# A projection and a feed-forward result that stay in their PSUM banks through norm and residual

## The chip, the cores and the metric

The kernel runs on all 8 cores of one Trainium2 chip. Every core works through four of the 32 sequences by itself, with no exchange between cores. A core has five instruction queues: TensorE (PE in the rows), VectorE (DVE), ScalarE (ACT), GpSimd (POOL) and SyncE (SP, which here only issues DMAs). TensorE writes its products into PSUM, eight banks of 128 x 512 float32; everything else lies in SBUF. The metric is the device time in microseconds (us) of the slowest core, median of several runs.

## The reference

The input is 32 sequences of 256 tokens with 128 features. The computation is one residual block around an mLSTM and one around a two-layer transformer with local attention:

```python
x = x + layernorm(mlstm(layernorm(x)))
x = x + layernorm(ffn_block(layernorm(x)))      # two layers

# the end of mlstm: hs is [tokens, 512]
mu, var = mean(hs), var(hs)
hn = (hs - mu) * rsqrt(var + 1e-5) * ln_g + ln_b
out = hn @ W_out.T                              # [tokens, 128]

# the end of each transformer layer
h = a * gelu(g)
x = x + h @ w2 + b2                             # [tokens, 128]
```

All tensors are float32. The change touches what happens to `out` (its normalisation, and the sum with `x`), and to the result of the second layer, `x + h @ w2 + b2` (its normalisation, and the sum with `x`).

## The kernel before, in words

A sequence is held as two tiles of 128 tokens by 128 features (`NT` = 2), so a tensor of one sequence is 128 x 256. Each sequence b has its own SBUF tiles: `x_in` (the input and later the residual stream), `stream` (its left part is called `straight`), `nrm` (a scratch tile for normalised values), `stats`, `mv` (mean and variance), `rstd`, `shift`.

The work of a sequence is cut into named stages, 25 for the mLSTM, 31 or 33 for a layer. The table `SLOTS` gives, for every stage and sequence, a slot on each of the five engines; an engine runs its stages in the order of the slots, all four sequences mixed. A second table, `BANKS`, gives for each claim of a PSUM bank by TensorE, in TensorE's order, the digit of the bank. A claim waits until the last user of the bank has given it free (`use.free`), so how long VectorE or ScalarE holds a bank decides when TensorE may write it again. There are 331 claims. Neither table is worked out at run time.

These stages matter here, all on VectorE, in the order in which they act on one sequence:

- `mlstm_project` (`project_out`, L1245): the product with `W_out` was made with the raw `hs`, and the norm of `hs` is put in afterwards. VectorE first makes `nrm = out_sums * shift - out_bias` (L1249, two instructions, one per tile), waits for the bank of the product, makes `nrm = bank * rstd - nrm` (L1255, two), gives the bank free, and takes the statistics of `nrm` (L1121 and L1125).
- GpSimd turns the variance into `rstd` (L821 and L822).
- `mlstm_residual` (L1262): `normalise` (L1134, two instructions, `nrm` in place), `x_in = nrm + x_in` (L1264), and statistics of `x_in`.
- `mlstm_out`: normalises `x_in` into `straight` (L1134). SyncE then moves rows of `straight` by one token with three DMAs (`stream<-stream`), and TensorE turns the result (`layer_in`, L434).
- `mlp_down` (`mlp_residual`, L1323): `straight = bank + straight` (L1325), and the bank is free.
- `final_stats` and `final` (L1335): statistics of `straight`, `normalise` in place (L1134), `straight = straight + x_in` (L1337), and SyncE stores it.

Stages that stand beside these in VectorE's queue and come up below: `weights0` to `weights2` multiply decays into mLSTM scores (L1218 and L1225, bank and SBUF in, SBUF out); `query` and `key` make the rotary products (`rotary_product`, L1277, bank and table in; behind a key also the sums of squares, L1280) and give the bank free at L1283; `scores` takes row maxima (L1290); `probs` copies turned probabilities out of a bank (L1295); `heads_out` divides and gates (L1235 to L1237). GpSimd adds the halves of a rotary product (L874), scales queries and keys (`norms`, L881) and the probabilities (`scaled`, L889).

## Time and profile before

| | us |
|---|---|
| median of 3 runs | 288.15 (287.18 to 289.57) |
| the profiled execution, its own time | 287.95 |
| its span on the slowest core (core 1) | 286.1 |
| spans of the eight cores | 282.4 to 286.1 |
| TensorE busy on core 1 | 250.3 (87%) |
| VectorE | 202.5 (71%) |
| ScalarE | 192.0 (67%) |
| GpSimd | 172.6 (60%) |

The profiled execution is 0.20 us below the median, and 1.85 us of it lie outside the span of core 1. The profile covers the span from the first to the last instruction. TensorE's granted clock was 0.977 of 2.4 GHz as a mean over core 1's span. In the rows, "busy" is the time in which an engine ran instructions of that group, and a bracket behind a row says how long the engine stood idle before it and what ended the wait. A line number belongs to the kernel before.

### The profile page before, as it was taken

How to read it: one execution, taken by the hardware profiler on the slowest of the kernel's cores; microseconds unless marked ns; L12 is line 12 of the kernel's file. 1: busy time of each engine (PE TensorE's matmuls, PEld its weight loads, DVE VectorE, ACT ScalarE, POOL GpSimd, SP SyncE). 2: the span in 40 equal slices, each digit the busy share in tenths (PEclk: the TensorE clock that was granted, in tenths of full speed). 3: DMA queues.
4: the chain of work that ended last, by engine and by line, in shares of the span. 5: the costliest groups of instructions: out<-in, count | busy, mean ns of one | idle time of the engine just before them, and what ended most of it. 6: DMA issues, size and time to landing. Idle time of an engine off the chain costs nothing.

```text
span 286.1 us, 6813 instructions; the slowest of 8 cores (282.4 to 286.1 us)
## 1 busy us (share of the span) xinstructions
PE 250.3 (87%) x2488; PEld 186.5 (65%) x2488; DVE 202.5 (71%) x452; ACT 192.0 (67%) x581; POOL 172.6 (60%) x224
## 2 busy tenths in 40 slices
PE   0779999899979969889869999989998989899991
PEld 0349585877856516558855876758656856698891
DVE  4387735388877998779896845789589358556585
ACT  1076389636642618699789889867999988794330
POOL 4678152836773268989937732886759548952212
PEclk9998899999979988999999999999999999999997
DMA  6980000000000002110000000200020000100001
GB/s 116 318 303 28 0 1 3 2 0 2 9 3 9 2 0 64 23 39 2 10 11 19 21 18 3 46 11 0 21 58 19 11 0 21 32 9 11 10 21 55
DMA packets 9859, 9.56 MB, mean 33 GB/s; under 512 B 5729, under 2 KB 7777, under 8 KB 9698
## 3 DMA queue, kind: packets, MB, share of 16 engines
q1 hardware_dynamic: 9538, 8.57, 11.7%
q10 hardware_dynamic: 288, 0.56, 0.5%
q8 instruction: 20, 0.33, 0.5%
q14 instruction: 13, 0.11, 0.1%
HBM read 5.45 MB, written 0.52 MB: 21 GB/s over the span
## 4 chain that ended last, share of the span: by engine, by line
DVE 33%; PE 31%; DMA 8%; issue 8%; POOL 7%; ACT 6%; SPq 6%; DVEq 1%; POOLq 0%; ACTq 0%
DVE prod L1277 8%; DMA stream<-stream 5%; PE bank L562 5%; SPq L732 5%; DVE nrm L1134 3%; DMA x_in<-x 3%; PE bank L457 3%; DVE stats L1121 3%; PE bank L498 3%; PE bank L469 3%; PE bank L627 2%; PE bank L628 2%; PE bank L604 2%; POOL work L889 2%; PE bank L639 2%
## 5 line engine op out<-in xcount | busy, mean ns | idle before, releaser
L874 POOL TENSOR_TENSOR rotr<-prod 128x512 f32<-128x512 f32 x32 | 40.8, 1274 | 20.8 <-DVEq L1284 17.9
L562 PE MATMUL bank<-wqkv_sb,sT 128*128 128x512 f32 x96 | 47.5, 620 | 4.8 <-DVEq L1283 2.4
L1041 ACT ACTIVATE work<-bank,nbias 128x128 f32<-128x128 f32 x128 | 45.4, 397 | 2.1 <-DVE nbias L1290 1.9
L889 POOL TENSOR_TENSOR work<-work,rden 128x512 f32<-128x512 f32 x32 | 32.8, 1045 | 19.3 <-DVE rden L1303 15.3
L1277 DVE TENSOR_TENSOR prod<-bank,rot 128x1024 f32<-128x1024 f32 x32 | 39.0, 1218 | 7.1 <-ACT sqr L1013 3.6
L881 POOL TENSOR_TENSOR rotr<-rotr,rs 128x1024 f32<-128x1024 f32 x16 | 30.4, 1905 | 5.9 <-ACT rs L1024 4.4
L562 PEld LDWEIGHTS bank<-wqkv_sb,sT 128*128 128x128 f32 x96 | 16.9, 194 | 22.0 <-issue 12.1
L1041 ACT ACTIVATION_READ_ACCUMULATOR work<-bank,nbias 128x1 f32 x128 | 30.3, 237 | 0.0
L821 POOL TENSOR_SCALAR veps<-mv 128x2 f32<-128x2 f32 x24 | 5.4, 226 | 35.7 <-DVEq L1128 35.7
L1290 DVE TENSOR_REDUCE nbias<-bank 128x4 f32<-128x512 f32 x32 | 20.7, 684 | 6.4 <-PE bank L593 5.1
L1013 ACT ACTIVATE sqr<-bank 128x512 f32<-128x512 f32 x32 | 18.6, 611 | 1.8 <-PE bank L562 1.5
L1280 DVE TENSOR_REDUCE ss<-sqr 128x16 f32<-128x1024 f32 x16 | 19.3, 1208 | 0.0
L457 PE MATMUL bank<-nT,mw 128*128 128x256 f32 x64 | 18.7, 446 | 0.2 <-DMA mw<-mlstm_w_in 0.2
L822 POOL TENSOR_TENSOR rstd<-veps,minus_half 128x2 f32<-128x2 f32 x24 | 17.3, 722 | 2.0
L1218 DVE TENSOR_TENSOR work<-bank,work 128x512 f32<-128x512 f32 x16 | 10.0, 684 | 11.8 <-PE bank L498 7.6
L571 PE MATMUL bank<-ident,rotr 128*128 128x128 f32 x128 | 17.1, 277 | 1.4 <-POOL rotr L881 1.0
L604 PE MATMUL bank<-ident,work 128*128 128x128 f32 x128 | 17.5, 275 | 0.6 <-POOL work L889 0.6
L571 PEld LDWEIGHTS bank<-ident,rotr 128*128 128x128 f32 x128 | 14.1, 141 | 4.6 <-issue 2.1
L469 PE MATMUL bank<-mw,nT 128*128 128x512 f32 x32 | 16.4, 614 | 0.6 <-DVE work L1218 0.6
L593 PE MATMUL bank<-kT,qT 64*64 64x128 f32 (+1 forms) x512 | 16.8, 258 | 0.0
L604 PEld LDWEIGHTS bank<-ident,work 128*128 128x128 f32 x128 | 14.5, 141 | 3.4 <-issue 1.6
L981 ACT ACTIVATE work<-bank,src_bias 128x256 f32<-128x256 f32 x32 | 16.2, 506 | 0.4 <-DVEq L1212 0.3
(152 smaller groups left out, 628.3 us busy)
## 6 DMA issues: line engine op xcount, KB each, us to landing
work<-v SPq DMA_DIRECT2D x16, 128.0 KB, 2.3
wqkv_sb<-wqkv_in SPq DMA_DIRECT2D x1, 1536.0 KB, 12.6
stream<-stream SPq DMA_DIRECT2D x16, 56.0 KB, 2.0
work<-w_in SPq DMA_DIRECT2D x1, 682.0 KB, 8.4
x_in<-x SPq DMA_DIRECT2D x4, 128.0 KB, 9.0
mw<-mlstm_w_in ACTq DMA_DIRECT2D x1, 512.0 KB, 8.3
mw<-mlstm_w_in SPq DMA_DIRECT2D x1, 512.0 KB, 8.0
wo_sb<-wo_in SPq DMA_DIRECT2D x1, 512.0 KB, 11.8
```

The costliest lines, as they stand in the source:

```text
L457: last = T.matmul(use.tile[:, e * SEQ:(e + 1) * SEQ], w[:, p2 * P:(p2 + 1) * P], nT[b][:, :], start=True, stop=True)
L469: last = T.matmul(use.tile[:, :], nT[b][:, t * P:(t + 1) * P], w, start=True, stop=not gate)
L562: T.matmul(use.tile[:, :], sT[b][:, t * P:(t + 1) * P], wqkv_sb[:, l - 1, w * HD:(w + 1) * HD], start=True, stop=True))
L571: last = T.transpose(use.tile[:, k * P:(k + 1) * P], flat[:, k * P:(k + 1) * P], ident[:, :])
L604: last = T.transpose(use.tile[:, j * P:(j + 1) * P], probs[b][k][:, h, :], ident[:, :])
L874: link(g.tensor_tensor(added, straight_on, crossed[:, :, ::-1, :], ALU.add))
L881: g.tensor_tensor(qk, qk, flat.unsqueeze(2).broadcast_to([P, 2 * H, D]), ALU.mult)\
L889: g.tensor_tensor(part, part, rsum[b][:, t, e:H:2].unsqueeze(2).broadcast_to([P, 4, P]), ALU.mult)\
L1041: ins = A.activation(probs[b][t][:, h, :], use.tile[:, j * P:(j + 1) * P], ACT.Exp, bias=nbias[b][:, t, h:h + 1], accum_out=rsum[b][:, t, ...
L1277: V.tensor_tensor(prod[w][:, :, :, :], src, tab, ALU.mult).then_inc(v_step.sem, 1)
L1280: V.tensor_reduce(ss[b][:, t, :, :], sq_tile[b, l, t][:, :, :, :], axis=AXX, op=ALU.add)\
L1290: V.tensor_reduce(nbias[b][:, t, slice(i, H, 2)], tile[:, :].rearrange("p (h t) -> p h t", h=4), axis=AXX, op=ALU.max, negate=True).then_i ...
```

## The change

Three things are edited by hand and one by table.

1. `project_out` now waits for the bank first. Its first pair of instructions is `bank = bank * rstd + out_bias`, its second `bank = out_sums * shift + bank`, both written into the bank; `out_sums` is stored with its sign turned for that. The statistics are taken from the bank.
2. `mlstm_residual` normalises in the bank and adds from it: `x_in = bank + x_in`. Only then is the bank free.
3. For the second layer, `mlp_residual` writes `bank = bank + straight` and keeps the bank. `final_stats` reads it, `final` normalises in it and writes `straight = bank + x_in`; the bank is given free behind that. The signal for the store is given by VectorE's queue after it has waited for the last add, where before the add carried it.
4. `SLOTS` and `BANKS` are new. On TensorE 146 of 245 stages stand at another position, on ScalarE 145 of 225, on VectorE 112 of 223, on GpSimd 48 of 123, on SyncE 9 of 36; most move by one to three places. The number of instructions stays the same on every engine.

```diff
@@ mlstm stages and one place of BANKS (the rest of both tables likewise) @@
-        "mlstm_project": (( 56,  49, 109,  67), None, ( 40,  37,  85,  50), ( 30,  26,  65,  39), None),
+        "mlstm_project": (( 56,  50, 107,  70), None, ( 40,  37,  83,  53), ( 31,  27,  64,  41), None),
...
+                def result(use):
+                    return use.tile[:, 0:SEQ].rearrange("p (t c) -> p t c", t=NT)
+
...
-                    V.tensor_copy(out_sums[:, :], wait_full(use)[:, 0:C]).then_inc(use.free, 1)
+
+                    V.tensor_scalar(out_sums[:, :], wait_full(use)[:, 0:C], -1.0, None, ALU.mult).then_inc(use.free, 1)
...
                     use = made[b, l, "project"][0]
                     dve.wait_ge(rstd_ready[b].sem, rstd_ready[b].next())
+                    wait_full(use)
                     for t in range(NT):
-                        V.scalar_tensor_tensor(nrm[b][:, t, :], out_sums[:, :], shift[b][:, t:t + 1], out_bias[:, :], ALU.mult, ALU.subtract)\
-                         .then_inc(v_step.sem, 1)
+                        V.scalar_tensor_tensor(result(use)[:, t, :], result(use)[:, t, :], rstd[b][:, t:t + 1], out_bias[:, :],
+                                               ALU.mult, ALU.add).then_inc(v_step.sem, 1)
                         v_step.next()
-                    wait_full(use)
                     dve.wait_ge(v_step.sem, v_step.seen)
                     for t in range(NT):
-                        V.scalar_tensor_tensor(nrm[b][:, t, :], use.tile[:, t * C:(t + 1) * C], rstd[b][:, t:t + 1], nrm[b][:, t, :],
-                                               ALU.mult, ALU.subtract).then_inc(v_step.sem, 1)
+                        V.scalar_tensor_tensor(result(use)[:, t, :], out_sums[:, :], shift[b][:, t:t + 1], result(use)[:, t, :],
+                                               ALU.mult, ALU.add).then_inc(v_step.sem, 1)
                         v_step.next()
                     dve.wait_ge(v_step.sem, v_step.seen)
+                    stats_of(b, result(use))
+
+                def mlstm_residual(b, l):
+                    use = made[b, l, "project"][0]
+                    normalise(b, result(use), result(use))
+                    link(V.tensor_tensor(x_in[b][:, :, :], result(use), x_in[b][:, :, :], ALU.add))
                     dve.sem_inc(use.free, 1)
-                    stats_of(b, nrm[b])
-
-                def mlstm_residual(b, l):
-                    normalise(b, nrm[b], nrm[b])
-                    link(V.tensor_tensor(x_in[b][:, :, :], nrm[b][:, :, :], x_in[b][:, :, :], ALU.add))
                     stats_of(b, x_in[b])
...
                     use = made[b, l, "down"][0]
+                    if l == DEPTH:
+                        link(V.tensor_tensor(result(use), wait_full(use)[:, 0:SEQ].rearrange("p (t c) -> p t c", t=NT),
+                                             straight[b], ALU.add))
+                        return
...
                 def final(b, l):
-                    normalise(b, straight[b], straight[b])
-                    V.tensor_tensor(straight[b], straight[b], x_in[b][:, :, :], ALU.add).then_inc(y_ready[b].sem, 1)
+                    use = made[b, l, "down"][0]
+                    normalise(b, result(use), result(use))
+                    link(V.tensor_tensor(straight[b], result(use), x_in[b][:, :, :], ALU.add))
+                    dve.sem_inc(y_ready[b].sem, 1)
+                    dve.sem_inc(use.free, 1)
```

How the table moves the stages is seen best in the queues themselves. The digit behind `nrm`, `x_in` or `stats` is the sequence, that behind `bank` the bank.

VectorE, the projection of sequence 3 and its residual, in the kernel before:

```order
L1249 SCALAR_TENSOR_TENSOR nrm3<-out_sums,shift3,out_bias 128x128 x2
L1255 SCALAR_TENSOR_TENSOR nrm3<-bank7,rstd3,nrm3 128x128 x2
L1121 BN_STATS stats3<-nrm3 128x6 x2
L1125 BN_AGGR mv3<-stats3 128x2 x2
L1218 TENSOR_TENSOR work2<-bank6,work2 128x2x256
L1218 TENSOR_TENSOR work2<-bank2,work2 128x2x256
L1218 TENSOR_TENSOR work2<-bank4,work2 128x2x256
L1218 TENSOR_TENSOR work2<-bank0,work2 128x2x256
L1277 TENSOR_TENSOR prod1<-bank7,rot 128x1024
L1280 TENSOR_REDUCE ss1<-sqr0 128x16
L1225 TENSOR_TENSOR work2<-bank1,work2 128x4x128
L1225 TENSOR_TENSOR work2<-bank3,work2 128x4x128
```

The same place with the change, on to the end of the residual:

```order
L1254 SCALAR_TENSOR_TENSOR bank1<-bank1,rstd3,out_bias 128x128 x2
L1259 SCALAR_TENSOR_TENSOR bank1<-out_sums,shift3,bank1 128x128 x2
L1124 BN_STATS stats3<-bank1 128x6 x2
L1128 BN_AGGR mv3<-stats3 128x2 x2
L1229 TENSOR_TENSOR work2<-bank0,work2 128x4x128
L1229 TENSOR_TENSOR work2<-bank5,work2 128x4x128
L1137 TENSOR_SCALAR bank1<-bank1,mv3,rstd3 128x128 x2
L1268 TENSOR_TENSOR x_in3<-bank1,x_in3 128x256
L1124 BN_STATS stats3<-x_in3 128x6 x2
L1128 BN_AGGR mv3<-stats3 128x2 x2
```

Before, a further rotary product stood between the last row shown and the residual; now the `weights0` and `weights1` products and a key's rotary product have gone ahead of the projection, and only `weights2` stands between it and its residual.

VectorE, the projection of sequence 2 and its residual, before:

```order
L1249 SCALAR_TENSOR_TENSOR nrm2<-out_sums,shift2,out_bias 128x128 x2
L1255 SCALAR_TENSOR_TENSOR nrm2<-bank2,rstd2,nrm2 128x128 x2
L1121 BN_STATS stats2<-nrm2 128x6 x2
L1125 BN_AGGR mv2<-stats2 128x2 x2
L1307 TENSOR_TENSOR stream1<-bank6,stream1 128x2x128
L1303 RECIPROCAL rden0<-rden0 128x8
L1134 TENSOR_SCALAR nrm2<-nrm2,mv2,rstd2 128x128 x2
L1264 TENSOR_TENSOR x_in2<-nrm2,x_in2 128x256
```

and with the change:

```order
L1254 SCALAR_TENSOR_TENSOR bank3<-bank3,rstd2,out_bias 128x128 x2
L1259 SCALAR_TENSOR_TENSOR bank3<-out_sums,shift2,bank3 128x128 x2
L1124 BN_STATS stats2<-bank3 128x6 x2
L1128 BN_AGGR mv2<-stats2 128x2 x2
L1300 COPY kT1<-bank4 128x4x128
L1308 RECIPROCAL rden0<-rden0 128x8
L1137 TENSOR_SCALAR bank3<-bank3,mv2,rstd2 128x128 x2
L1268 TENSOR_TENSOR x_in2<-bank3,x_in2 128x256
```

The length of the piece is about the same; a copy of probabilities has taken the place of an attention residual.

TensorE with the change, where bank 3 is written again after the projection of sequence 2. The projection itself stands 45 rows further up:

```order
L604 MATMUL bank5<-ident,work0 128x128 x4
L604 MATMUL bank4<-ident,work0 128x128 x4
L552 MATMUL bank7<-wo_sb,qT1 128x128 x8
L616 MATMUL bank2<-qT0,v0 64x128 x8
L571 MATMUL bank3<-ident,rotr1 128x128 x4
L571 MATMUL bank5<-ident,rotr1 128x128 x4
```

Between the projection and this claim lie 11 claims of other banks, where before there were 6. For sequences 1, 0 and 3 it is 12, 14 and 12 claims where it was 8, 6 and 7.

## Rows read from the trace of the kernel before

**Rows 1.** The page, busy time of each engine on core 1.
```profile
PE 250.3 (87%) x2488; PEld 186.5 (65%) x2488; DVE 202.5 (71%) x452; ACT 192.0 (67%) x581; POOL 172.6 (60%) x224
```

**Rows 2.** Busy time by stretch of 20 us; clock, DMA share and GB/s last.
```profile
100.00:120.00 20.00, 15.89 (x148) 8.88 (x147) 18.09 (x32) 10.43 (x31) 15.73 (x16) 0.91 0.14 31
120.00:140.00 20.00, 18.75 (x210) 14.19 (x210) 15.85 (x31) 19.27 (x79) 17.95 (x21) 1.00 0.07 15
140.00:160.00 20.00, 16.30 (x181) 12.03 (x180) 16.56 (x30) 16.16 (x53) 13.50 (x15) 1.00 0.07 14
```

**Rows 3.** VectorE's groups by form: count, busy us, mean ns of one, idle before.
```profile
L1134 DVE TENSOR_SCALAR nrm<-stream,mv,rstd 128x128 f32<-128x128 f32 x16 | 7.3, 496 | 3.4 <-POOL rstd L822 3.0 <-DVE prod L1277 0.2 <-DVE mv L1125 0.2
L1134 DVE TENSOR_SCALAR nrm<-nrm,mv,rstd 128x128 f32<-128x128 f32 x8 | 6.2, 819 | 0.8 <-DVE qT L1237 0.2 <-DVE prod L1277 0.2 <-POOL rstd L822 0.2
L1249 DVE SCALAR_TENSOR_TENSOR nrm<-out_sums,shift,out_bias 128x128 f32<-128x128 f32 x8 | 4.2, 561 | 0.7 <-DVE prod L1277 0.3 <-DVE qT L1237 0.3
L1264 DVE TENSOR_TENSOR x_in<-nrm,x_in 128x256 f32<-128x256 f32 x4 | 4.0, 1006 | 0.1
L1325 DVE TENSOR_TENSOR stream<-bank,stream 128x256 f32<-128x256 f32 x8 | 3.4, 421 | 3.7 <-PE bank L640 3.3
L1255 DVE SCALAR_TENSOR_TENSOR nrm<-bank,rstd,nrm 128x128 f32<-128x128 f32 x8 | 2.4, 347 | 0.4
L1134 DVE TENSOR_SCALAR stream<-stream,mv,rstd 128x128 f32<-128x128 f32 x8 | 2.4, 341 | 0.2 <-DVE mv L1125 0.2
L1171 DVE COPY out_bias<-bank 128x128 f32<-128x128 f32 x1 | 0.3, 278 | 0.0
L1290 DVE TENSOR_REDUCE nbias<-bank 128x4 f32<-128x512 f32 x32 | 20.7, 684 | 6.4 <-PE bank L593 5.1 <-DVE stream L1307 0.2 <-DVE prod L1277 0.2
L1121 DVE BATCH_NORM_STATS2 stats<-qT 128x6 f32<-128x512 f32 x8 | 5.1, 684 | 1.0 <-POOL qT L860 0.7
```

**Rows 4.** Instructions of VectorE in order of time: start, duration, instruction.
```profile
88.48 1.66 DVE L1249 SCALAR_TENSOR_TENSOR nrm<-out_sums,shift,out_bias 128x128 f32<-128x128 f32 x2 [0.26 <-DVE prod L1277]
99.31 1.59 DVE L1134 TENSOR_SCALAR nrm<-nrm,mv,rstd 128x128 f32<-128x128 f32 x2 [0.25 <-DVE prod L1277]
100.94 2.01 DVE L1264 TENSOR_TENSOR x_in<-nrm,x_in 128x256 f32<-128x256 f32 x1
136.40 0.85 DVE L1249 SCALAR_TENSOR_TENSOR nrm<-out_sums,shift,out_bias 128x128 f32<-128x128 f32 x2
140.16 2.92 DVE L1134 TENSOR_SCALAR nrm<-nrm,mv,rstd 128x128 f32<-128x128 f32 x2 [0.20 <-POOL rstd L822]
143.12 1.16 DVE L1264 TENSOR_TENSOR x_in<-nrm,x_in 128x256 f32<-128x256 f32 x1
```

**Rows 5.** GpSimd in order of time, around the same places.
```profile
99.30 1.27 POOL L874 TENSOR_TENSOR rotr<-prod 128x512 f32<-128x512 f32 x1 [2.18 <-DVEq L1284]
100.74 1.92 POOL L881 TENSOR_TENSOR rotr<-rotr,rs 128x1024 f32<-128x1024 f32 x1 [0.18 <-POOL rotr L874]
140.10 1.90 POOL L881 TENSOR_TENSOR rotr<-rotr,rs 128x1024 f32<-128x1024 f32 x1
141.96 2.04 POOL L889 TENSOR_TENSOR work<-work,rden 128x512 f32<-128x512 f32 x2
```

**Rows 6.** TensorE in order of time, with the idle time before each.
```profile
92.74 1.12 PE L469 MATMUL bank<-mw,nT 128*128 128x512 f32 x2 [0.57 <-DVE work L1218]
105.31 1.96 PE L562 MATMUL bank<-wqkv_sb,sT 128*128 128x512 f32 x2 [2.45 <-DVEq L1283]
107.73 2.53 PE L562 MATMUL bank<-wqkv_sb,sT 128*128 128x512 f32 x4 [0.46 <-DVEq L1238]
134.53 2.05 PE L552 MATMUL bank<-w_out,kT 128*128 128x128 f32 x16
147.68 1.09 PE L616 MATMUL bank<-qT,v 128*64 128x128 f32 x16 [1.76 <-DVE qT L1295]
150.51 0.41 PE L434 MATMUL bank<-ident,stream 128*128 128x128 f32 x2 [0.75 <-DMA stream<-stream]
```

More of the change, by code:

```diff
@@ L43 @@
         "picks": (None, None, None, (  1,), None),
-        "masks": (None, None, None, (  5,), None),
-        "scale_weights": (None, (  6,), None, (  6,), None),
+        "masks": (None, None, None, (  4,), None),
+        "scale_weights": (None, (  7,), None, (  6,), None),
         "scale_tables": (None, None, None, (  7,), None),
@@ L110 @@
-    2: {
-        "layer_in": ((154, 144, 198, 176), (130, 118, 179, 151), None, None, None),
[22 rows of a table removed]
-        "residual": ((219, 203, 228, 221), None, (187, 176, 198, 190), None, ( 29,  28,  31,  30)),
-        "shifted": (None, None, (191, 179, 202, 195), (116, 113, 118, 117), None),
-        "shifted_norm": (None, None, (194, 183, 205, 197), None, None),
-        "mlp_in": ((227, 218, 238, 229), (212, 205, 219, 213), None, None, None),
[3 rows of a table removed]
-        "mlp_down": ((243, 233, 244, 239), None, (217, 203, 219, 211), None, None),
-        "final_stats": (None, None, (218, 204, 220, 212), (121, 119, 122, 120), None),
-        "final": (None, None, (221, 207, 222, 216), None, ( 33,  32,  35,  34)),
+        "x_stats": (None, None, (  0,   2,   5,   3), (  0,   2,   5,   3), None),
@@ new lines @@
+        "x_norm": (None, None, (  1,   8,  11,  10), None, None),
+        "x_turn": ((  0,  12,  13,  14), (  0,   8,   9,  10), None, None, None),
+        "gates": ((  1,  15,  16,  17), (  2,  12,  22,  19), (  4,  15,  16,  17), None, None),
+        "split": (None, None, (  6, None, None, None), (None,  10,  14,  12), None),
+        "heads_q": ((  2,  24,  61,  37), (  1,  15,  34,  23), None, None, None),
+        "gate_bias": ((  3,  20,  19,  22), None, (  7,  18,  19,  21), None, None),
@@ new lines @@
+        "heads_k": ((  7,  25,  64,  40), (  5,  16,  37,  26), None, None, None),
+        "heads_v": ((  4,  21,  52,  18), (  3,  13,  30,  11), None, None, None),
+        "heads_o": (( 41,  27,  73,  55), ( 27,  18,  43,  33), None, None, None),
[9 rows of a table added]
+        "outputs_stats": (None, None, ( 38,  29,  72,  47), ( 28,  22,  56,  37), None),
+        "outputs0": (( 51,  38, 103,  62), ( 29,  24,  75,  35), None, None, None),
+        "outputs1": (( 53,  42, 104,  68), ( 31,  28,  76,  40), None, None, None),
@@ new lines @@
+        "mlstm_project": (( 56,  50, 107,  70), None, ( 40,  37,  83,  53), ( 31,  27,  64,  41), None),
+        "mlstm_residual": (None, None, ( 46,  39,  86,  55), ( 36,  30,  66,  42), None),
+        "mlstm_out": (None, None, ( 48,  41,  92,  58), None, (  1,   0,  10,   2)),
+    },
+    1: {
+        "layer_in": (( 71,  63, 119,  87), ( 42,  36,  92,  52), None, None, None),
[22 rows of a table added]
+        "residual": ((132, 113, 164, 153), None, (105,  91, 135, 127), None, ( 13,   9,  19,  18)),
+        "shifted": (None, None, (110,  95, 142, 130), ( 78,  70,  94,  86), None),
+        "shifted_norm": (None, None, (113,  98, 145, 132), None, None),
+        "mlp_in": ((139, 123, 186, 163), (114,  96, 166, 140), None, None, None),
[3 rows of a table added]
+        "mlp_down": ((148, 138, 194, 171), None, (123, 114, 163, 143), None, ( 15,  14,  25,  20)),
+    },
@@ new lines @@
+    2: {
+        "layer_in": ((154, 144, 199, 175), (130, 118, 180, 152), None, None, None),
[22 rows of a table added]
+        "residual": ((218, 203, 229, 219), None, (187, 178, 199, 189), None, ( 29,  26,  31,  30)),
+        "shifted": (None, None, (191, 181, 203, 194), (116, 113, 118, 117), None),
+        "shifted_norm": (None, None, (195, 183, 206, 196), None, None),
+        "mlp_in": ((234, 220, 238, 228), (217, 205, 219, 211), None, None, None),
[3 rows of a table added]
+        "mlp_down": ((243, 233, 244, 235), None, (217, 204, 219, 207), None, None),
+        "final_stats": (None, None, (218, 205, 220, 208), (121, 119, 122, 120), None),
+        "final": (None, None, (221, 210, 222, 213), None, ( 33,  32,  35,  34)),
@@ L1327, in mlp_residual @@
                     dve.sem_inc(use.free, 1)
-                    if l == 1:
-                        dve.sem_inc(res_ready[b].sem, 1)
+                    dve.sem_inc(res_ready[b].sem, 1)
                 def x_stats(b, l):
```

31 lines of the change are left out of this document (5 added, 26 removed), and 116 rows, old and new, of the table SLOTS.

## The prediction

> **What bounds the kernel now.** I read the busy table first. TensorE is busy 250.3 of 286.1 us, VectorE 202.5 [rows 1]: no engine is full, so the end is set by TensorE's work and by the places where it stands idle for somebody. The stretches say where [rows 2]. From 100 to 120 us TensorE has only 15.89 of 20 us of work while VectorE has 18.09, so there VectorE leads. From 120 to 140 us ScalarE (19.27), TensorE (18.75) and GpSimd (17.95) are all nearly full. From 140 to 160 us TensorE falls to 16.30 again. Those of the mLSTM's touched operations that cost most stand between 88 and 145 us [rows 4], those of the last layer at the very end.
>
> Then VectorE's groups [rows 3]. Here the reader is to look at mean durations of one shape. An in-place normalisation of a 128x128 tile costs 819 ns in the mLSTM part (`nrm<-nrm`), but 341 ns in the last layer (`stream<-stream`), with the same instruction and shape. The add `x_in<-nrm,x_in` costs 1006 ns, while the add of the same size that takes one input from a bank costs 421. `nrm<-out_sums,shift,out_bias` costs 561, its neighbour that reads a bank 347. The dear ones have all tensor inputs in SBUF; those that read a bank are not dear anywhere.
>
> The order of time shows why [rows 4, 5]. VectorE's pair at 99.31 us lasts 1.59 us and the add at 100.94 lasts 2.01; GpSimd runs from 99.30 to 100.57 and from 100.74 to 102.66 us. The pair at 140.16 lasts 2.92 us and ends at 143.08; GpSimd runs L881 from 140.10 to 142.00, then L889 from 141.96 on, two instructions of about 1.02 us each. The add at 143.12 lasts 1.16 us and ends at 144.28, as GpSimd's second L889 has ended at 144.00. VectorE's instruction is held for as long as a GpSimd instruction in SBUF runs that started before it. This is a stall inside the instruction, so it stands in the busy time and in no wait.
>
> Last, TensorE's idle places [rows 6]. It waits 0.57 us at 92.74 for `weights` products that stand behind the 1.66 us pair of 88.48; 2.45 us at 105.31 for a bank that a rotary product behind the residual gives free; 0.46 at 107.73 for head outputs behind both; 1.76 at 147.68 for a copy behind the residual of sequence 2; and 0.75 at 150.51 for rows of `stream` that are moved after that residual. Together 5.99 us.
>
> **The change, part by part.**
>
> *Operands into the bank.* Per sequence of the mLSTM, two instructions of 561 ns, two of 819 and one of 1006 no longer have both tensor inputs in SBUF, or an in-place tile there. For a tensor_scalar that reads and writes a bank, and for any VectorE write into a bank, no row exists. The lower end is the plain copy out of a bank, 278 ns [rows 3]; the upper end is 421 ns, the bank-reading add with twice the elements; I take 347, the same shape with a bank input and one per-partition scalar. The statistics I leave at their price: over 512 columns a reduction from a bank and the statistics from SBUF both take 684 ns [rows 3]. The sum is 8 x (561 - 347) = 1.7 us, 8 x (819 - 347) = 3.8, 4 x (1006 - 421) = 2.3, and for the last layer 8 x (341 - 347) = 0: **7.8 us** less on VectorE. For the 32 instructions of 128x128 the ends are 32 x 0.074 = 2.4 us less gain and 32 x 0.069 = 2.2 us more, so 5.4 to 10.0.
>
> What the rows show against this is only the missing row: the in-place normalisation at 341 ns in SBUF has no bank twin. The Trainium skill, page "VectorE: DVE Perf Modes", section "Why PSUM operands drop a tier", speaks against the change: a float32 tensor_scalar with both sides in SBUF may run at two elements a cycle, with an operand in PSUM at one. By it each of the 16 normalising instructions would take an estimated 64 cycles of 0.96 GHz, 0.07 us, longer, and the sum would be 6.7 us instead of 7.8. No run here shows that yet.
>
> *What of it lies on the path.* A pair that is not held takes 2 x 0.30 us of busy time (2.4 us for 8 [rows 3]), an add 0.42. So in [rows 4] the held parts are 1.06 us at 88.48, 0.99 and 1.59 at 99.31 and 100.94, 0.25, 2.32 and 0.74 at 136.40, 140.16 and 143.12: 6.95 of the 7.8 us, each ahead of one of TensorE's waits. Ahead of the 0.57 stand 1.06; ahead of the 2.45 and the 0.46 another 2.58; ahead of the 1.76 and the 0.75 stand 3.31. Each is larger than the waits behind it (2.91 and 2.51 for the last two groups, the first of which also has the 1.06 for it). TensorE can thus win at most the 5.99 us of waits, not the 7.8. The 3.48 us of them before 110 us must still get through 120 to 140 us, where ScalarE and GpSimd are almost full [rows 2]. If ScalarE cannot start its work there earlier, nothing of it gets through and 2.51 are left. It was busy only 10.43 of 20 us just before, so a part will. Between 2.5 and 6.0 I take 4.2.
>
> *The wait for the bank comes first.* The first pair used to be done before the wait. For sequence 2 TensorE's product runs from 134.53 to 136.58 us [rows 6] and the pair started at 136.40 [rows 4]: VectorE would now stand for 0.2 us, with whatever is queued behind it, the copy of sequence 1 first. The other three I take as covered, and widen the end for them: 0 to 0.4 us, of which I take 0.2.
>
> *The bank is held longer.* For sequence 2 the residual ended at 144.28; less the 3.31 held it would end at 141.0, so the bank is full and not free for 141.0 - 136.6 = 4.4 us. The next claim of that bank now has 11 others before it. 331 claims in 286.1 us are 1.16 per us, so it comes some 9.5 us after. Cost nothing; the cover is the distance in claims, and without it TensorE would wait.
>
> *The last layer.* No row of GpSimd's holds these instructions up, 341 ns is the free price, and the add stays at 0.42. The signal to the store now follows the end of the add through the queue: 0 to 0.1 us.
>
> *The moved stages.* The residual of sequence 3 now comes with only two products of `weights2` behind its projection, so GpSimd's `rstd` has less cover. For the rest I know no price from the trace. What the move can alter most is who is held by GpSimd: the 16 `nrm<-stream` instructions stay in SBUF and cost 496 ns where 341 is free [rows 3], 2.5 us in all, which the new order may remove or double. I take 0 and keep -2.5 and +2.5.
>
> Sum: 4.2 - 0.2 = 4.0 us less. The profiled execution would take 287.95 - 4.0 = 283.95 us; it stands 0.2 below the median, so the median comes to **284.1 us**.
>
> **The rivals.**
>
> *The gain is taken back by other stalls (0.23).* The held time moves to instructions that stay in SBUF, or the full engines between 120 and 140 us let little through. For it: the 2.5 us just named and 17.95 us of GpSimd in 20. Against: GpSimd leaves 4.27 us open in the stretch before. 4.0 - 2.5 leaves 1.5, so 286.6 us, from 285.5 to 288.5.
>
> *The move brings as much again (0.15).* The new order also clears the 2.5 us that hold `nrm<-stream`, and the waits close behind them: 288.15 - 6.5 = 281.6 us, from 279.5 to 282.5.
>
> *Nothing is freed (0.05).* VectorE is held in the new form too, since `x_in`, `out_sums` and the per-partition scalars still come from SBUF. Against: 347 and 421 ns as means over eight instructions each, spread over the same stretches, with exactly such operands. Then 288 us.
>
> *Slower: TensorE runs out of banks (0.07).* Its place is the next claim of a projection's bank. It decides once the residual comes more than about 5 us later than worked out above (9.5 - 4.4), for instance when GpSimd has an L881 and a pair of L889 (1.90 + 2.04 us [rows 5]) and a rotary add (1.27) to do before `rstd`. What one wait for a bank costs is in the trace, 2.45 us [rows 6]. Late at three of the four sequences is 7.4 us, less the 4.0 won: 291.5 us, from 289.5 to 294. Against it speaks the distance, 11 to 14 claims where there were 6 to 8. The Trainium skill ("PSUM — Partial Sum Buffer", section "Summary: rules for kernel authors") asks to evacuate promptly; by that rule the long hold is this rival.
>
> **How the numbers follow.** My forecast gets the remaining 0.50. Its own range is 282.1 (all 6.0 us of waits) to 286.1 (2.5 less 0.4 and 0.1). A measurement of this kernel tells about 1% from no change, 2.9 us, so faster means below 285.3 and slower above 291.0. Faster: 0.43 of my 0.50, 0.15 and 0.02 of the first rival, 0.60. Slower: 0.05 of the last, and 0.01 for a move gone wrong, 0.06. The rest, 0.34, is no change. The range leaves out about 0.07 on either side, the better half of the second rival and the last one: 280.8 to 288.7 us.
>
> **What will show it.** The normalisation in the bank near 350 ns and not 819, the add near 421 and not 1006, with the smallest and the mean duration alike: the first step. TensorE's 2.45 us wait for L1283 and the 1.76 us for the copy gone or below 0.5: the second. VectorE's busy time near 194.7 us: the sum. Wrong it would be if these durations fall and the waits of TensorE sum to the same as before, if `nrm<-stream` rises above 600 ns, or if waits for the bank release behind the residual appear. Normalisation at 400 ns or above would speak for the tier.

## The result and the profile after

The changed kernel takes **285.7 us** as a median of 20 runs, the kernel before 288.3 us as a median of 20 on the same chip. The ratio is **0.991, 95% interval 0.988 to 0.993**, which is 2.7 us less. That is 1.6 us above the predicted 284.1 us and inside the range of 280.8 to 288.7 us.

In some runs of any of these kernels part of the cores get a lower TensorE clock and take longer, so the ratios and the times of the experiments leave those runs out, and beside them stands the **core median**, the median span of all single cores with a mean granted clock of 0.96 or more. It is 283.9 to 284.1 us for the kernel before and 281.0 us for the change.

The page of the kernel after, busy time of each engine, core 0 (span 283.4 us):

```profile
PE 251.4 (89%) x2484; PEld 187.1 (66%) x2488; DVE 196.6 (69%) x452; ACT 195.1 (69%) x583; POOL 172.6 (61%) x224
```

Against [rows 1] VectorE lost 5.9 us of busy time, where the prediction had 7.8 (194.7 us left). The other engines have nearly the same work, ScalarE 3.1 us more.

VectorE's groups by form: count, busy us, mean ns of one, then the idle time before them.

```profile
L1137 DVE TENSOR_SCALAR bank<-bank,mv,rstd 128x128 f32<-128x128 f32 x16 | 5.9, 412 | 1.3 <-POOL rstd L822 0.5 <-DVE mv L1128 0.3 <-DVE stream L1346 0.2
L1137 DVE TENSOR_SCALAR nrm<-stream,mv,rstd 128x128 f32<-128x128 f32 x16 | 5.8, 403 | 1.0 <-POOL rstd L822 0.4 <-DVE mv L1128 0.3 <-DVE prod L1282 0.2
L1137 DVE TENSOR_SCALAR stream<-x_in,mv,rstd 128x128 f32<-128x128 f32 x8 | 4.0, 546 | 0.6 <-DVE mv L1128 0.3 <-DVE stream L1312 0.2
L1259 DVE SCALAR_TENSOR_TENSOR bank<-out_sums,shift,bank 128x128 f32<-128x128 f32 x8 | 2.5, 353 | 0.1
L1254 DVE SCALAR_TENSOR_TENSOR bank<-bank,rstd,out_bias 128x128 f32<-128x128 f32 x8 | 2.5, 353 | 0.7 <-DVE qT L1241 0.3 <-PE bank L552 0.3
L1268 DVE TENSOR_TENSOR x_in<-bank,x_in 128x256 f32<-128x256 f32 x4 | 1.7, 424 | 0.1
```

The forms of [rows 3] and their heirs: the pair with all inputs in SBUF went from 561 to 353 ns, the mLSTM's normalisation from 819 to 412, the add from 1006 to 424. The normalisation of the last layer is in the first group too; it went up, from 341 to 412. Two groups that the change does not touch moved as well. `nrm<-stream` fell from 496 to 403, and `stream<-x_in` rose to 546 from this row of the kernel before:

```profile
L1134 DVE TENSOR_SCALAR stream<-x_in,mv,rstd 128x128 f32<-128x128 f32 x8 | 2.6, 366 | 0.3 <-DVE mv L1125 0.3
```

VectorE in order of time, at the place of [rows 4] where the 2.92 us pair was, and then GpSimd beside it:

```profile
133.08 0.74 DVE L1137 TENSOR_SCALAR bank<-bank,mv,rstd 128x128 f32<-128x128 f32 x2 [0.49 <-POOL rstd L822]
133.85 0.42 DVE L1268 TENSOR_TENSOR x_in<-bank,x_in 128x256 f32<-128x256 f32 x1
138.26 2.04 DVE L1137 TENSOR_SCALAR stream<-x_in,mv,rstd 128x128 f32<-128x128 f32 x2 [0.25 <-DVE stream L1312]
```

```profile
133.01 2.04 POOL L889 TENSOR_TENSOR work<-work,rden 128x512 f32<-128x512 f32 x2
...
138.17 2.04 POOL L889 TENSOR_TENSOR work<-work,rden 128x512 f32<-128x512 f32 x2
```

GpSimd starts the same pair of L889 twice. At 133.01 VectorE's pair in the bank starts 0.07 us behind it and takes 0.74 us. At 138.17 the pair from `x_in` to `stream`, which stays in SBUF on both sides, starts 0.09 us behind it and takes 2.04 us. The operation, the shape and GpSimd's work are the same; only where the tiles lie differs. The Trainium skill ("SBUF — State Buffer", section "Who interferes with whom") says of VectorE's two-port modes that whoever issues first gets the port pair that VectorE shares with GpSimd, and the other fully blocks; an instruction with at most one SBUF input outside these modes does not contend. The two pairs agree.

TensorE in order of time, where [rows 6] had its waits:

```profile
103.64 2.98 PE L562 MATMUL bank<-wqkv_sb,sT 128*128 128x512 f32 x6 [1.28 <-DVEq L1242]
107.14 1.07 PE L571 MATMUL bank<-ident,rotr 128*128 128x128 f32 x8 [0.29 <-DVEq L1288]
...
145.14 0.59 PE L434 MATMUL bank<-ident,stream 128*128 128x128 f32 x2 [1.87 <-DMA stream<-stream]
```

Waits of 0.57, 2.45, 0.46, 1.76 and 0.75 us stood here, 5.99 in all. Now 1.28, 0.29 and 1.87 stand here, 3.44 in all, so 2.55 us are gone.

The stretches, as in [rows 2]:

```profile
100.00:120.00 20.00, 18.18 (x162) 10.31 (x160) 17.60 (x32) 15.91 (x47) 17.26 (x20) 1.00 0.20 44
120.00:140.00 20.00, 17.76 (x258) 15.01 (x256) 17.80 (x36) 19.12 (x84) 18.73 (x19) 1.00 0.02 5
```

TensorE works 18.18 instead of 15.89 us from 100 to 120 us, and ScalarE 15.91 instead of 10.43. From 120 to 140 us ScalarE and GpSimd are as full as before (19.12 and 18.73), and TensorE has less there, 17.76 instead of 18.75. So ScalarE did start earlier. The new order alone gives part of this: in the kernel with only the tables exchanged, below, ScalarE has 13.31 us from 100 to 120 us.

So much fits the prediction. But the trace of one kernel can't say whether the new operands did it or the new order, as both came at once. That is what the experiments are for.

### The profile page after: what moved, and what is told of

It reads as the page before. It is cut to its first block, busy times and chain, and to the rows that moved or that the text cites. A ratio compares the mean times of both kernels' runs of the same rounds, so it can differ in the third digit from the quotient of the medians.

```text
span 283.4 us, 6811 instructions; the slowest of 8 cores (278.6 to 283.4 us)
## 1 busy us (share of the span) xinstructions
PE 251.4 (89%) x2484; PEld 187.1 (66%) x2488; DVE 196.6 (69%) x452; ACT 195.1 (69%) x583; POOL 172.6 (61%) x224
## 4 chain that ended last, share of the span: by engine, by line
PE 29%; DVE 25%; POOL 16%; ACT 8%; issue 8%; DMA 7%; SPq 5%; DVEq 1%; POOLq 0%
PE bank L562 6%; DVE prod L1282 5%; PE bank L552 5%; POOL rotr L874 4%; POOL rotr L881 4%; SPq L732 4%; DMA stream<-stream 4%; PE bank L469 4%; DMA x_in<-x 3%; ACT work L1041 3%; PE bank L498 3%; DVE stats L1124 3%; POOL work L889 3%; PE bank L604 2%; POOL qT L860 2%
## 5 line engine op out<-in xcount | busy, mean ns | idle before, releaser
L562 PE MATMUL bank<-wqkv_sb,sT 128*128 128x512 f32 x96 | 45.2, 608 | 1.4 <-DVEq L1242 1.3
L889 POOL TENSOR_TENSOR work<-work,rden 128x512 f32<-128x512 f32 x32 | 32.7, 1044 | 19.3 <-DVE rden L1308 13.4
L562 PEld LDWEIGHTS bank<-wqkv_sb,sT 128*128 128x128 f32 x96 | 17.3, 194 | 19.2 <-issue 14.1
L604 PE MATMUL bank<-ident,work 128*128 128x128 f32 x128 | 18.6, 285 | 1.4 <-POOL work L889 1.3
L604 PEld LDWEIGHTS bank<-ident,work 128*128 128x128 f32 x128 | 15.2, 147 | 5.2 <-POOL work L889 2.7
L469 PE MATMUL bank<-mw,nT 128*128 128x512 f32 x32 | 17.1, 639 | 0.2
L457 PE MATMUL bank<-nT,mw 128*128 128x256 f32 x64 | 16.9, 414 | 0.0
```

The lines of the kernel that those rows point to most:

```text
L469: last = T.matmul(use.tile[:, :], nT[b][:, t * P:(t + 1) * P], w, start=True, stop=not gate)
L562: T.matmul(use.tile[:, :], sT[b][:, t * P:(t + 1) * P], wqkv_sb[:, l - 1, w * HD:(w + 1) * HD], start=True, stop=True))
L604: last = T.transpose(use.tile[:, j * P:(j + 1) * P], probs[b][k][:, h, :], ident[:, :])
L889: g.tensor_tensor(part, part, rsum[b][:, t, e:H:2].unsqueeze(2).broadcast_to([P, 4, P]), ALU.mult)\
```

## The experiments

**The whole change again**, beside the parts.

> The change as it is, for comparison on the same chip with the three below. Both theories: ratio to the kernel before 0.990 as measured (0.988 to 0.993), 285.5 us.

Measured: 285.0 us, ratio 0.991 [0.988, 0.994]; VectorE busy 196.6 us. The result repeats.

**Only the tables.** The instructions of the kernel before, in the order of the kernel after.

```diff
@@ the kernel before @@
-        "mlstm_project": (( 56,  49, 109,  67), None, ( 40,  37,  85,  50), ( 30,  26,  65,  39), None),
+        "mlstm_project": (( 56,  50, 107,  70), None, ( 40,  37,  83,  53), ( 31,  27,  64,  41), None),
...  (all of SLOTS and BANKS from the kernel after)
```

> The kernel before, with SLOTS and BANKS of the change, so the old instructions in the new order. Theory 1 (the gain is VectorE's held time, the order alone brings little): 287 to 290 us, ratio 0.996 to 1.006, VectorE busy again near 201 us, normalisation in the mLSTM and the add of the residual held again in this order, with 3 us or more of held time in them. Theory 2 (the new order brings the gain, the bank form nothing that counts): 285 to 286 us, ratio about 0.991, whatever is held.

Measured: 286.3 us, ratio 0.994 [0.991, 0.997], 1.8 us less than before; core median 282.0. That lies between the two theories. VectorE's groups in this kernel:

```profile
L1134 DVE TENSOR_SCALAR nrm<-stream,mv,rstd 128x128 f32<-128x128 f32 x16 | 5.8, 404 | 1.0 <-POOL rstd L822 0.4 <-DVE mv L1125 0.3 <-DVE prod L1277 0.2
L1134 DVE TENSOR_SCALAR nrm<-nrm,mv,rstd 128x128 f32<-128x128 f32 x8 | 4.2, 573 | 0.7 <-POOL rstd L822 0.3 <-DVE qT L1237 0.2 <-DVE mv L1125 0.2
L1249 DVE SCALAR_TENSOR_TENSOR nrm<-out_sums,shift,out_bias 128x128 f32<-128x128 f32 x8 | 4.2, 563 | 0.4 <-DVE qT L1237 0.3
L1264 DVE TENSOR_TENSOR x_in<-nrm,x_in 128x256 f32<-128x256 f32 x4 | 1.7, 424 | 0.1
```

The order alone brings the add in SBUF from 1006 to 424 ns and the in-place normalisation from 819 to 573: 2.3 and 2.0 us of the held time that I had credited to the operands. It also brings `nrm<-stream` from 496 to 404, 1.5 us. In the new order VectorE is mostly elsewhere when GpSimd runs. What is left for the operands is 8 x (573 - 412) and 8 x (563 - 353), 3.0 us.

The place of [rows 4] with the 2.92 us pair is one where the operands still matter. VectorE and GpSimd, in this kernel:

```profile
136.35 2.06 DVE L1134 TENSOR_SCALAR nrm<-nrm,mv,rstd 128x128 f32<-128x128 f32 x2 [0.25 <-POOL rstd L822]
```

```profile
136.28 2.04 POOL L889 TENSOR_TENSOR work<-work,rden 128x512 f32<-128x512 f32 x2
```

This is the cleanest evidence for the mechanism. It is the same pair as that of 133.08 us in the kernel after, in the same order, and again 0.07 us behind GpSimd's pair of L889. In SBUF it takes 2.06 us, in the bank 0.74.

TensorE's 2.45 us wait is gone in this kernel as well, and one like the 1.28 us one is already there:

```profile
106.38 2.99 PE L562 MATMUL bank<-wqkv_sb,sT 128*128 128x512 f32 x6 [1.30 <-DVEq L1238]
...
141.90 1.09 PE L616 MATMUL bank<-qT,v 128*64 128x128 f32 x16 [1.08 <-DVE qT L1295]
```

At the places of [rows 6] stand 0.16, 1.30, 0.26, 1.08 and 1.46 us, 4.26 in all. Of the 2.55 us that the change took away there, 1.73 belong to the order and 0.82 to the operands, which end the 1.08 us wait for the copy behind the residual.

**Only the operands, in the old order.** The instructions of the kernel after, with the old `SLOTS`. The bank digits of the kernel before can't be used unchanged, as they would have TensorE claim a bank that the residual of sequence 3 has still to free; so 1, 6 and 7 are exchanged from claim 103 on.

```diff
@@ the kernel after @@
-        "mlstm_project": (( 56,  50, 107,  70), None, ( 40,  37,  83,  53), ( 31,  27,  64,  41), None),
+        "mlstm_project": (( 56,  49, 109,  67), None, ( 40,  37,  85,  50), ( 30,  26,  65,  39), None),
...  (all of SLOTS from the kernel before)
-    "5740231605237460235174203263265306517340634025021672723165401654723564071235640235710267413540627135",
+    "5713624056152401567324105106251672350410546170370261326732150436271504715630241567031250436072451360",
...
```

> The new instructions with SLOTS of the kernel before. In BANKS only digits 1, 6 and 7 trade places from claim 103 on, so that the bank of sequence 3's projection can stay held. Theory 1: the freed 7 us of VectorE less 0.55 us for the slower normalisation pay on the path as forecast, 2 to 3.5 us less: 285 to 286.5 us, ratio 0.988 to 0.994, and TensorE's 2.45 us wait for the rotary product's bank gone. Theory 2: 288 us, ratio 0.998 to 1.003. If banks held with only 7 to 9 claims of distance cost something (the bank rival), it is slower than the change: TensorE waits for a bank release behind a residual, 1 us or more in one place.

Measured: 295.5 us, ratio **1.026** [1.022, 1.031], 7.6 us slower than before; core median 291.8. Neither theory gave a slower kernel; the condition set beside them, held banks with only 7 to 9 claims of distance, did. TensorE in order of time:

```profile
71.02 1.16 PE L469 MATMUL bank<-mw,nT 128*128 128x512 f32 x2 [2.54 <-DVEq L1269]
84.78 0.44 PE L434 MATMUL bank<-ident,stream 128*128 128x128 f32 x2 [3.00 <-DVEq L1269]
100.43 2.07 PE L469 MATMUL bank<-mw,nT 128*128 128x512 f32 x2 [3.67 <-DVE work L1229]
```

L1269 is the release of the bank behind the residual. TensorE waits 2.54 and 3.00 us for it, and 1.4 us at a third place: 6.9 us together. VectorE's busy time is 197.1 us, as low as it should be. The operands free VectorE, and TensorE runs out of banks. The 3.67 us in the last row come from my exchange of digits: L469 waits for the bank of a `weights2` product of sequence 2, which it now claims 8 instead of 16 claims later. So this run leaves open whether the distance between claims or the old order of the stages costs the time.

**Near banks.** The kernel after, its order untouched, only digits of `BANKS` relabelled: the projection's bank is taken by the 6th claim behind it instead of the 12th to 15th, and no other bank is claimed sooner than in the change. In the kernel before it was the 7th to 9th.

```diff
@@ BANKS of the kernel after; the first new digit is the 86th @@
-    "0123456701234567034516724571246572415607342156073421650734126375401263754012637540132674013256742316",
+    "0123456701234567034516724571246572415607342156073421650734126375401263754012637540132574013265042315",
...
```

> The kernel after with its instructions and its order untouched; only the digits of BANKS are relabelled so that the bank of each mLSTM projection is claimed again 6 claims later, where the kernel after leaves 12 to 15. Theory 'distance' (the order table and the bank table together are what lets the projection stay in its bank): TensorE stands idle for the VectorE residual that gives the bank back, 1 to 3 us at each of two to four places, 287.5 to 294 us, ratio 1.00 to 1.02 against the kernel before. Rival 'order only' (the 2.5 and 3.0 us waits of the kernel with the old order came from the old order of the stages, not from the distance between claims): no idle time of TensorE is released by the mLSTM residual beyond 0.5 us in the sum, and the time is that of the change, 285.1 +- 0.8 us, ratio 0.988 to 0.994.

Measured: 298.3 us in a single run; the core median, of 16 spans, is 292.5 us, 11.5 us above the change. TensorE's waits on core 6, span 289.8 us (us in total, times, longest):

```profile
PE bank L457 <- DVEq L1269: 3.9, 1, 3.9
PE bank L585 <- DVEq L1269: 3.3, 1, 3.3
PE bank L483 <- DVEq L1269: 3.1, 1, 3.1
PE bank L562 <- DVEq L1269: 2.4, 1, 2.4
```

Four waits, one for each sequence, 12.7 us in all, with not one stage moved. "Distance" stands and "order only" has fallen. The time is above the 294 us at which I had ended that theory's range: all four residuals were late, and by 2.4 to 3.9 us where I had allowed 1 to 3.

**The last layer back in SBUF.** Everything else of the change stays.

```diff
@@ the kernel after @@
-                    if l == DEPTH:
-                        link(V.tensor_tensor(result(use), wait_full(use)[:, 0:SEQ].rearrange("p (t c) -> p t c", t=NT),
-                                             straight[b], ALU.add))
-                        return
...
-                    use = made[b, l, "down"][0]
-                    normalise(b, result(use), result(use))
-                    link(V.tensor_tensor(straight[b], result(use), x_in[b][:, :, :], ALU.add))
-                    dve.sem_inc(y_ready[b].sem, 1)
-                    dve.sem_inc(use.free, 1)
+                    normalise(b, straight[b], straight[b])
+                    V.tensor_tensor(straight[b], straight[b], x_in[b][:, :, :], ALU.add).then_inc(y_ready[b].sem, 1)
```

> The change, with the second layer's end put back to SBUF: its result leaves the bank, is normalised and summed in SBUF, and the add carries the store's signal again. Theory A (the tier: 410 ns in the bank against 341 in SBUF, and two pairs of it at the very end): 0.1 to 0.4 us faster than the change, normalisation 341 ns again, nothing else moved. Theory B (held time also threatens the last layer): as the change or slower, with one of these instructions above 500 ns.

> The version with the last layer's result in SBUF once more, beside a different set of runs. Theory 'the last layer's part of the change costs time': 283.8 to 285.0 us, ratio 0.983 to 0.988, below the change's 0.991, and the stretch from the end of the last BN_AGGR to the end of the last add is 2.2 to 2.3 us against 2.8 us. Rival 'the 0.6 us between them was chance': ratio 0.989 to 0.992.

Measured: 284.2 us, ratio **0.985** [0.981, 0.990], and again 0.987 [0.984, 0.991]; core medians 279.4 and 279.6, against 281.0 of the change. **This is the fastest version**, some 1.5 us ahead of the change. Theory A had the sign and named the dearer normalisation, but with 0.1 to 0.4 us it was too small. The end of VectorE's work, first in this version (core 3), then in the repeated change (core 0):

```profile
277.54 0.25 DVE L1128 BATCH_NORM_AGGREGATE mv<-stats 128x2 f32<-128x6 f32 x2
277.94 0.60 DVE L1137 TENSOR_SCALAR stream<-stream,mv,rstd 128x128 f32<-128x128 f32 x2 [0.15 <-DVE mv L1128]
278.57 0.42 DVE L1342 TENSOR_TENSOR stream<-stream,x_in 128x256 f32<-128x256 f32 x1
278.98 0.60 DVE L1137 TENSOR_SCALAR stream<-stream,mv,rstd 128x128 f32<-128x128 f32 x2
279.61 0.43 DVE L1342 TENSOR_TENSOR stream<-stream,x_in 128x256 f32<-128x256 f32 x1
```

```profile
279.81 0.25 DVE L1128 BATCH_NORM_AGGREGATE mv<-stats 128x2 f32<-128x6 f32 x2
280.20 0.74 DVE L1137 TENSOR_SCALAR bank<-bank,mv,rstd 128x128 f32<-128x128 f32 x2 [0.15 <-DVE mv L1128]
280.98 0.42 DVE L1346 TENSOR_TENSOR stream<-bank,x_in 128x256 f32<-128x256 f32 x1
281.65 0.74 DVE L1137 TENSOR_SCALAR bank<-bank,mv,rstd 128x128 f32<-128x128 f32 x2 [0.25 <-DVE stream L1346]
282.42 0.42 DVE L1346 TENSOR_TENSOR stream<-bank,x_in 128x256 f32<-128x256 f32 x1
```

From the end of the last aggregate to the end of the last add it is 2.25 us in SBUF and 2.78 us in the bank. GpSimd has nothing to run here, so the bank has nothing to save. Two differences are in the rows: each pair takes 0.74 instead of 0.60 us, and VectorE starts the second pair 0.25 us after the first add instead of right behind it, as it waits for the add's end and then gives two signals itself (the store's and the bank's).

**Signal and operands apart.** Two more kernels: the change with the store's signal on the add (built twice), and the SBUF version with the signal behind it. The first takes both signals out of VectorE's queue for the sequences 0, 2 and 3, whose banks nobody claims again. Sequence 1 ends first and its bank is claimed once more, so it keeps both.

```diff
@@ the kernel after; sequence 1, the first to end, keeps the old way @@
-                    link(V.tensor_tensor(straight[b], result(use), x_in[b][:, :, :], ALU.add))
-                    dve.sem_inc(y_ready[b].sem, 1)
-                    dve.sem_inc(use.free, 1)
+                    ins = V.tensor_tensor(straight[b], result(use), x_in[b][:, :, :], ALU.add)
+                    if b == 1:
+                        link(ins)
+                        dve.sem_inc(y_ready[b].sem, 1)
+                        dve.sem_inc(use.free, 1)
+                    else:
+                        ins.then_inc(y_ready[b].sem, 1)
@@ the version with the last layer in SBUF @@
-                    V.tensor_tensor(straight[b], straight[b], x_in[b][:, :, :], ALU.add).then_inc(y_ready[b].sem, 1)
+                    link(V.tensor_tensor(straight[b], straight[b], x_in[b][:, :, :], ALU.add))
+                    dve.sem_inc(y_ready[b].sem, 1)
```

> The change, with one difference in the last layer: for the sequences 0, 2 and 3 the add itself carries the signal that starts the store of the output, where the change gives it by an instruction behind the add. If the 0.25 us gap of VectorE between the two adds of the last sequence comes from that link, it goes, and the stretch from the last BN_AGGR to the end of the last add is 2.5 us where the change has 2.8 us; the whole time falls by 0 to 0.3 us, ratio 0.989 to 0.991. Rival: the gap stays, so it is the price of an add that reads a bank, and only the SBUF form (2.25 us) is free of it.

> The change with the signal on the add once more. Theory 'form and signal each cost their own part': half of the 1.5 us between the change and the SBUF version comes back, 284.3 to 285.0 us, ratio 0.986 to 0.989, stretch 2.45 us. Rival 'the bank form costs it all': ratio 0.990 to 0.992, as the change.

> The version with the last layer's result in SBUF, with one difference: the signal for the store is given behind the add, as in the change. Theory 'form and signal each cost their own part': the 0.25 us gap of VectorE ahead of the next pair appears here too, the stretch from the last BN_AGGR to the end of the last add is 2.5 us (2.25 + 0.25), and the cores take 0.5 to 0.9 us more than the version with the signal on the add: ratio 0.988 to 0.991. Rival 'the signal costs only beside a bank': the stretch stays at 2.25 us and the ratio at 0.985 to 0.988.

| last layer | signal | last aggregate to last add | first of the four last residuals to last add | core median | ratio |
|---|---|---|---|---|---|
| SBUF | on the add | 2.25 us | 13.39 us | 279.4 and 279.6 | 0.985, 0.987 |
| SBUF | behind it | 2.43 us | 14.04 us | 280.3 | 0.989 [0.985, 0.993] |
| bank | on the add | 2.45 and 2.44 us | 13.90 us | 280.3 and 280.6 | 0.988 [0.984, 0.992] (second run) |
| bank | two behind it (the change) | 2.78 us | 14.58 us | 281.0 | 0.991 |

The end of VectorE's work with the bank and the signal on the add (the second run of it):

```profile
278.14 0.74 DVE L1137 TENSOR_SCALAR bank<-bank,mv,rstd 128x128 f32<-128x128 f32 x2 [0.15 <-DVE mv L1128]
278.91 0.42 DVE L1346 TENSOR_TENSOR stream<-bank,x_in 128x256 f32<-128x256 f32 x1
279.25 0.73 DVE L1137 TENSOR_SCALAR bank<-bank,mv,rstd 128x128 f32<-128x128 f32 x2
```

The 0.25 us gap is gone. With SBUF and the signal behind the add it is there, with 0.15 us:

```profile
280.21 0.43 DVE L1342 TENSOR_TENSOR stream<-stream,x_in 128x256 f32<-128x256 f32 x1
280.79 0.60 DVE L1137 TENSOR_SCALAR stream<-stream,mv,rstd 128x128 f32<-128x128 f32 x2 [0.15 <-DVE stream L1342]
```

The ratios expected by "form and signal each cost their own part" came true for both kernels. The first build of the signal on the add was expected to save 0 to 0.3 us, and its core median is 0.7 us lower. The gap in SBUF is 0.15 and not 0.25 us, with one signal in place of two. The intervals of neighbouring ratios overlap, and the core medians differ by 0.5 to 1.1 us for each part, so the sizes are read from the rows.

The last stretch shows only 0.53 of the 1.5 us that the cores lose, because each of the four sequences has such an end. VectorE's first residual of the last layer, in the SBUF version (core 3) and in the repeated change (core 0):

```profile
266.65 0.42 DVE L1330 TENSOR_TENSOR stream<-bank,stream 128x256 f32<-128x256 f32 x1
```

```profile
268.26 0.43 DVE L1331 TENSOR_TENSOR bank<-bank,stream 128x256 f32<-128x256 f32 x1
```

From there to the end of the last add it is 13.39 and 14.58 us, and each form has its own value within 0.03 us on all eight cores. So 1.19 us of the loss arise here. The bank form costs 0.51 us with the signal on the add and 0.54 with it behind, about what four pairs of 0.14 us more come to. The signals cost 0.65 us in SBUF (one for each of four sequences) and 0.68 in the bank (two for each of three). The two parts add up. Part of it passes through TensorE, which waits for a `work` of L1325 behind the earlier ends: 0.9 us in the change, 0.4 in the SBUF version. The 0.3 to 0.4 us that are left of the 1.5 are not located.

**One step further into the bank.** On the SBUF version: the mLSTM residual is added in the bank, the next norm reads it there, and a copy to `x_in` and the release follow. This aims at the 2.04 us pair that is still held.

```diff
@@ the version with the last layer in SBUF @@
-                    link(V.tensor_tensor(x_in[b][:, :, :], result(use), x_in[b][:, :, :], ALU.add))
-                    dve.sem_inc(use.free, 1)
-                    stats_of(b, x_in[b])
+                    link(V.tensor_tensor(result(use), result(use), x_in[b][:, :, :], ALU.add))
+                    stats_of(b, result(use))
+
+                def mlstm_out(b, l):
+                    use = made[b, l, "project"][0]
+                    normalise(b, straight[b], result(use), res_ready[b])
+                    link(V.tensor_copy(x_in[b][:, :, :], result(use)))
+                    dve.sem_inc(use.free, 1)
```

> The version with the last layer's result in SBUF (284.5 us, ratio 0.985), and one step more: the mLSTM residual is added in the bank, its statistics and the norm behind them are read from the bank, and only then is the sum copied to x_in and the bank freed. Theory 'SBUF pairs are what is held beside GpSimd': the residual with two SBUF operands (stream<-x_in, mean 0.55 us and one pair of 2.04 us in the kernel after) becomes 0.42 to 0.43 us for each with no long one, which frees 1.5 to 2 us of VectorE; the copies add 4 x 0.42 = 1.7 us behind the signal to TensorE; the sum of VectorE's busy time stays within 0.5 us, and the time goes by what TensorE waits for: 283.5 to 284.5 us, ratio 0.982 to 0.986. Rival 'bank comes first': the bank is held 1 to 3 us longer for each sequence and TensorE waits for it, 285.5 to 288 us, with idle time of TensorE that the copy or its signal ends.

Measured, by the core median alone: 285.6 us, of 24 spans, 6 us above the version that it is built on. VectorE's groups (core 2, span 281.7 us), and then TensorE's waits:

```profile
L1137 DVE TENSOR_SCALAR stream<-bank,mv,rstd 128x128 f32<-128x128 f32 x8 | 2.9, 405 | 0.6 <-DVE mv L1128 0.3 <-DVE stream L1317 0.2
L1274 DVE COPY x_in<-bank 128x256 f32<-128x256 f32 x4 | 1.7, 415 | 0.0
```

```profile
PE bank L562 <- DVEq L1275: 3.8, 1, 3.8
...
PE bank L524 <- DVEq L1275: 1.3, 1, 1.3
...
PE bank L571 <- DVEq L1275: 1.0, 1, 1.0
```

The pair is no longer held, 405 ns where it had 544, and the four copies cost the 1.7 us expected. But the release at L1275 now stands behind the next `rstd`, and TensorE waits 6.1 us for it. The rival "bank comes first" was right in kind and too low in size: it said 1 to 3.5 us more than the 284.5 us of the version it is built on, and the cores show 6. VectorE gains here as it did in the change, but the distance between claims, untouched, no longer covers the hold.

## Why the prediction was right and wrong

The sign was right and the size was too large: -4.0 us forecast, -2.7 measured. The interval excludes no change, but 285.7 us lies on the wrong side of the 285.3 us that the prediction itself set for "faster", and also within the range of its first rival (285.5 to 288.5). Some steps missed and partly cancelled, so that the total lies in the range is in part luck. The ratios of the three nested versions give these parts: the order alone -1.8 us; the mLSTM's operands on top of it, from 0.994 to 0.985 or 0.987, -2.4 and -1.9; the last layer on top of that +1.6 and +1.0. Each carries 1 to 1.5 us of uncertainty. The core medians give -1.9, -2.5 and +1.5.

*Operands into the bank.* 7.8 us forecast. By the durations of before and after it is 8 x (561 - 353) = 1.7, 8 x (819 - 412) = 3.3, 4 x (1006 - 424) = 2.3, and for the last layer 8 x (341 - 412) = -0.6: 6.7 us, inside the bounds of 5.4 to 10.0. The mis-sized term is the price of the normalisation in the bank, 412 ns and not 347. It lies near my upper end of 421. The 71 ns above the SBUF form agree with the 0.07 us that the prediction estimated from the Trainium skill ("VectorE: DVE Perf Modes", section "Why PSUM operands drop a tier"). The sum by that estimate, 6.7 us, was the better one.

*The attribution.* The prediction gave all of the held time to the operands and nothing to the order. The kernel with the tables alone shows 4.3 of the mLSTM's 7.3 us gone (1.7 + 3.3 + 2.3) without a single changed operand. The mechanism, being held by a GpSimd instruction that started before, was right. That the operands were needed to avoid it was not: the order avoids much of it too.

*What lies on the path.* 4.2 of 5.99 us of TensorE's waits forecast, 2.55 gone. The lower end, 2.5, was the one to take. The 0.57, 2.45 and 1.76 us waits went, but in the new order 1.28 us for L1242 stand ahead of the same L562, and the wait for rows of `stream` grew from 0.75 to 1.87 us. With the tables alone 1.73 of the 2.55 us are gone already. This is the small form of my first rival: the gain taken back by waits that were next in line.

*The wait for the bank comes first.* 0.2 us; VectorE's idle time ahead of L1254 for TensorE's product is 0.3 us over all eight. Right.

*The bank is held longer.* Cost nothing, cover the distance. Right, and this was the step with the most weight in it: with 6 claims in place of 12 to 15 the same kernel waits 12.7 us for the release. The rival "TensorE runs out of banks" had a place, a price and a mechanism that the runs confirm (2.4 to 3.9 us for each wait, 2.45 was taken). The table alone decided that it did not happen.

*The last layer.* Failed. It was taken as 0 for the operands and 0 to 0.1 us for the signal; it costs 1.0 to 1.6 us by the ratios and 1.19 us in the rows, about half of it for the form and half for the signals. That is half or more of what the mLSTM's operands bring. The rows to see it were there: the SBUF form at its free 341 ns, and no work of GpSimd's beside it, so the bank could only add. The diff shows two signals behind each sequence's last add where VectorE's queue had none, and one fewer behind its residual, for all four sequences and not only the last.

*The moved stages.* Taken as 0 with plus and minus 2.5; the order alone brings 1.8 us. Half of my second rival came true (`nrm<-stream` from 496 to 403), while `stream<-x_in` went from 366 to 546 and gave back 1.4 us, nearly all of it in the 2.04 us pair above. Half of that comes with the order, 459 ns with the tables alone; the other half comes only with the operands, as VectorE's pair takes 1.35 us with the tables alone and 2.04 us in the change, where it meets GpSimd's pair of L889 at its very start. So held time moved to an instruction that stayed in SBUF, as the first rival said, but only 0.7 us of it. VectorE's busy time fell by 5.9 us and not by 6.7 for such moves among forms that the change leaves alone, 0.8 us more in sum.

## What to carry to other kernels

When a VectorE instruction on SBUF tiles is far above the mean of the same form elsewhere, lay GpSimd beside it in time; taking its operand from the PSUM bank ended the hold here for 0.07 us per 128x128 normalisation, so it pays where GpSimd works and only costs where GpSimd is idle. First count the claims until the bank is claimed again, since a bank that comes late cost TensorE 1 to 4 us at each place here. And when a change also reorders, run the order alone: it may bring part of what the edit gets the credit for.

## What the runs showed of the hardware

The signals that VectorE's own queue gives are not free. After an add whose end VectorE waits for, the next instruction starts 0.04 us later with no signal between, 0.15 us with one and 0.25 us with two, so about 0.1 us for each. The repeated change, with no signal between, then the second run of the SBUF version, with one:

```profile
278.81 0.43 DVE L1331 TENSOR_TENSOR bank<-bank,stream 128x256 f32<-128x256 f32 x1 [0.78 <-PE bank L640]
279.28 0.49 DVE L1124 BATCH_NORM_STATS2 stats<-bank 128x6 f32<-128x128 f32 x2
```

```profile
276.54 0.42 DVE L1330 TENSOR_TENSOR stream<-bank,stream 128x256 f32<-128x256 f32 x1 [0.68 <-PE bank L640]
277.11 0.49 DVE L1124 BATCH_NORM_STATS2 stats<-stream 128x6 f32<-128x128 f32 x2
```

The case with two is the one in the last layer of the change, the case with one behind the last layer's add in SBUF shows 0.15 us as well. I had put the signal at 0 to 0.1 us for the store alone, and had not counted that VectorE stands for it.
